# Adjacency tile 0 loaded ahead of row 0's second half of x, and a residual ahead of a shift on VectorE

## The diff under test

The load of adjacency tile 0 is asked for ahead of row 0's second half of x. ScalarE splits tile 0 before any of row 0's `nat_hi`, VectorE subtracts its residual before row 0's second statistics and interleaves the rest, and TensorE takes HIHI, HILO, LOHI for tile 0. Its four transposes wait for the first `rstd` and no longer for adjacency tile 0. Later on VectorE, row 1's second residual `a_lo` stands ahead of the second shift of norm 2.

```diff
--- before.py
+++ after.py
@@ -216,8 +216,9 @@
                 sp.dma_start(adj_raw[:, k, :], adj_t[k]).then_inc(adj_loaded[k], 16)
 
             load_x(0, 0)
+            load_adj(0)
             load_x(0, 1)
-            for k in range(T):
+            for k in range(1, T):
                 load_adj(k)
             sp.dma_start(w_sum[:, W0], l0_weight).then_inc(w_loaded[W0], 16)
             load_x(1, 0)
@@ -487,7 +488,7 @@
                     pe.matmul(proj_bank[s][b][:].rearrange("p (t d) -> p t d", d=D), two_rows[:],
                               bias_parts[:].unsqueeze(1).to_broadcast([P, HALF, D]), start=True, stop=False,
                               skip_group_check=True)
-            pe.wait_ge(adj_loaded[0], 16)
+            pe.wait_ge(rstd_ready, 1)
             for _ in range(BRIDGING_TURNS):
                 pe.transpose(ps_r[0][:, 0:P], ident[:], ident[:])
 
@@ -495,7 +496,10 @@
                 return mix(0, 0, j, k, i, start=(k == 0 and i == HIHI), stop=(k == T - 1 and i == HILO))
 
 
-            for k in range(T - 1):
+            for i in (HIHI, HILO, LOHI):
+                for j in range(J):
+                    first_mix(0, i, j)
+            for k in range(1, T - 1):
                 for i in (HIHI, LOHI):
                     for j in range(J):
                         first_mix(k, i, j)
@@ -664,9 +668,8 @@
                            ACT.Copy).then_inc(bias_high_ready, 1)
             act.wait_ge(bias_cleared, 1)
             act.activation(bias_parts[0:1, :], bias_row[0:1, :], ACT.Copy).then_inc(bias_parts_ready, 1)
-            norm_first(0, 0, range(1))
             split_adj(0)
-            norm_first(0, 0, range(1, HALF))
+            norm_first(0, 0)
             split_adj(1)
             norm_first(0, 1)
             split_adj(2)
@@ -884,16 +887,20 @@
             dve.tensor_tensor(two_rows[:], ident[:, 0:1].to_broadcast([P, P]),
                               ident[:, SQUARE:SQUARE + 1].to_broadcast([P, P]), ALU.add).then_inc(two_rows_ready, 1)
             dve.wait_ge(eps_ready, 1)
-            for b in range(J):
-                norm_stats(0, b)
-                norm_var(0, b)
-                norm_eps(0, b)
-                center(0, b * HALF)
-                center(0, b * HALF + 1)
+            norm_stats(0, 0)
+            norm_var(0, 0)
+            norm_eps(0, 0)
+            center(0, 0)
+            center(0, 1)
+            adj_rest(0)
+            norm_stats(0, 1)
             center_rest(0, 0)
-            adj_rest(0)
+            norm_var(0, 1)
             center_rest(0, 1)
+            norm_eps(0, 1)
+            center(0, 2)
             adj_rest(1)
+            center(0, 3)
             center_rest(0, 2)
             center_rest(0, 3)
             adj_rest(2)
@@ -926,8 +933,8 @@
             norm_eps(2, 1)
             norm_row(2, 0)
             norm_row(2, 1)
+            split_mixed(1, 1)
             norm_shift(2, 1)
-            split_mixed(1, 1)
             norm_row(2, 2)
             norm_row(2, 3)
             norm_rest(2, 0)
```

## What the kernel has to compute

```python
h = jnp.maximum(_layernorm(x, axis=-1), 0.0)
x = x + _L0_gnn_ref(h, adj, weight, bias)       # (adj @ h) @ weight + bias
h = jnp.maximum(_layernorm(x, axis=-1), 0.0)
x = x + _L1_gnn_ref(h, adj, adj, ...)

def _L1_gnn_ref(...):                           # gates, 3 steps
    h = x
    for _ in range(3):
        a_in = jnp.einsum('nm,bmd->bnd', in_mat, h)
        a_out = jnp.einsum('nm,bmd->bnd', out_mat, h)
        av = jnp.concatenate([a_in, a_out], axis=-1)
        z = sigmoid(_lin(av, w3_w, w3_b) + _lin(h, u3_w, u3_b))
        r = sigmoid(_lin(av, w4_w, w4_b) + _lin(h, u3_w, u3_b))
        hv = tanh(_lin(av, w5_w, w5_b) + _lin(r * h, u5_w, u5_b))
        h = (1.0 - z) * h + z * hv
    return h
```

## Baseline

| what | value |
|---|---|
| time, median of 3 runs | 147.83 us (147.73 to 147.85) |
| the profiled execution's own time | 147.76 us |
| its span on the slowest core | 146.2 us (the others 145.4 to 145.9) |
| TensorE busy | 139.2 us, 95% of the span |
| VectorE, ScalarE, GpSimd busy | 108.7, 76.9 and 29.1 us |
| granted TensorE clock of that core | 1.000 |
| chain of work that ended last, by engine | PE 79%, DVE 6%, DMA 6%, issue 3%, GpSimd 2% |
| a 128x512 residual on VectorE (L757), mean of 14 | 686 ns |

### One profiled run, no edit

One profiled execution on the slowest core, in us unless ns is written; L12 is line 12 of the kernel. 1 busy time (PEld: TensorE's weight loads), 2 busy tenths in 40 slices (PEclk: granted clock), 3 DMA queues, 4 the chain that ended last, 5 costly groups with the idle time before them and its releaser, 6 DMA issues.

```text
span 146.2 us, 2541 instructions; the slowest of 8 cores (145.4 to 146.2 us)
## 1 busy us (share of the span) xinstructions
PE 139.2 (95%) x657; PEld 116.3 (80%) x657; DVE 108.7 (74%) x231; ACT 76.9 (53%) x140; POOL 29.1 (20%) x50
## 2 busy tenths in 40 slices
PE   4999999999999999999999999999999999999970
PEld 4877888888888888888888888888888888888970
DVE  1896998899997995958588686288681794456882
ACT  3484267556875843944439542486444673144650
POOL 2313309667290050000500005000040000000000
PEclk9999999999999999999999999999999999999999
DMA  4999203930041021110211102212012111030004
GB/s 122 217 224 341 105 4 25 127 66 0 8 100 44 0 63 54 54 40 9 72 54 51 41 9 54 63 45 53 0 32 73 40 48 27 0 143 0 2 4 144
DMA packets 9746, 9.36 MB, mean 64 GB/s; under 512 B 2306, under 2 KB 6916, under 8 KB 9732
## 3 DMA queue, kind: packets, MB, share of 16 engines
q1 hardware_dynamic: 8528, 7.62, 18.4%
q0 software_dynamic: 1200, 1.57, 6.2%
q10 hardware_dynamic: 4, 0.00, 0.0%
HBM read 4.46 MB, written 1.05 MB: 38 GB/s over the span
## 4 chain that ended last, share of the span: by engine, by line
PE 79%; DVE 6%; DMA 6%; issue 3%; SPq 2%; POOL 2%; DVEq 1%; ACT 0%; POOLq 0%; ACTq 0%
PE ps_a L347 22%; PE ps_z L357 8%; PE ps_z L356 8%; PE ps_z L358 8%; PE ps_v L357 7%; PE ps_v L358 7%; PE ps_v L356 7%; DMA xs<-x 6%; PE ps_r L357 4%; PE ps_r L356 4%; PE ps_r L358 4%; DVE stats L703 1%; SPq L216 1%; DVE a_lo L757 1%; POOL rstd L279 1%
## 5 line engine op out<-in xcount | busy, mean ns | idle before, releaser
L327 POOL DMA_DIRECT2D staging<-staging x16 | 7.9, 499 | 58.4 <-DVE staging L793 58.4
L581 ACT ACTIVATE a_hi<-ps_a 128x512 fp32r<-128x512 f32 x14 | 8.4, 597 | 16.8 <-PE ps_a L347 16.8
L757 DVE TENSOR_TENSOR a_lo<-ps_a,a_hi 128x512 fp32r<-128x512 f32 x14 | 9.4, 686 | 8.4 <-ACT a_hi L581 8.4
L347 PE MATMUL ps_a<-adj_hi,nat_hi 128*128 128x512 f32 x56 | 15.6, 391 | 0.1
L347 PE MATMUL ps_a<-adj_lo,nat_hi 128*128 128x512 f32 x56 | 15.5, 393 | 0.0
L347 PE MATMUL ps_a<-adj_hi,nat_lo 128*128 128x512 f32 x56 | 15.3, 389 | 0.0
L618 ACT ACTIVATE r<-r,gate_bias 128x512 f32<-128x512 f32 x12 | 8.4, 725 | 11.9 <-DVE r L821 11.9
L821 DVE TENSOR_TENSOR r<-ps_r,hu 128x512 f32<-128x512 f32 x12 | 8.1, 687 | 8.1 <-PE ps_r L358 8.1
L844 DVE TENSOR_TENSOR v<-v,z 128x512 f32<-128x512 f32 x10 | 6.9, 694 | 8.4 <-ACT v L644 8.4
L644 ACT ACTIVATE v<-ps_v,gate_bias 128x512 f32<-128x512 f32 x10 | 6.9, 688 | 10.5 <-PE ps_v L358 10.5
L347 PEld LDWEIGHTS ps_a<-adj_hi,nat_lo 128*128 128x128 f32 x56 | 10.5, 188 | 2.2
(11 more groups left out here) (117 smaller groups left out, 339.2 us busy)
## 6 DMA issues: line engine op xcount, KB each, us to landing
staging<-staging SPq DMA_DIRECT2D x48, 32.0 KB, 1.9
outs<-xs SPq DMA_DIRECT2D x40, 32.0 KB, 1.9
xs<-x SPq DMA_DIRECT2D x4, 256.0 KB, 6.3
staging<-adj_t SPq DMA_DIRECT2D x4, 256.0 KB, 5.5
w_sum<-gate_weights SPq DMA_DIRECT2D x3, 256.0 KB, 8.3
w_sum<-gate_weights POOLq DMA_DIRECT2D x3, 256.0 KB, 5.2
w_sum<-u_weights SPq DMA_DIRECT2D x2, 256.0 KB, 8.4
staging<-staging POOLq DMA_DIRECT2D x16, 32.0 KB, 1.7
```

The costliest lines, as they stand in the source:

```text
L327: pool.dma_start(landed_square(e, (e + 2) % G), state_square(e, (e + 2) % G)).then_inc(opposite_moved[c], 16)
L347: return pe.matmul(mix_bank[q][j][:], rows[s][:, k, tile(j)], columns[:, k, :], start=start, stop=stop, skip_group_check=True)
L581: act.activation(to, sums, ACT.Copy).then_inc(a_hi_ready, 1)
L757: dve.tensor_tensor(to, sums, high.bitcast(F32), ALU.subtract).then_inc(a_lo_ready, 1)
```

## Measured

Run time stayed within half a per cent, up by 0.43%.

The change made the kernel slower: 148.36 us median of 14 runs against 147.84 of 14, ratio 1.0043 with a 95% interval of 1.0023 to 1.0063, about 0.6 us. Some executions of every kernel are lengthened by a lower granted clock on one or two cores; the ratios, and the times given for the swap of the two loads alone, are of the executions without that. The profiled execution took 148.31 us, with a span of 146.8 us on the slowest core, now core 2 (145.2 to 146.8 over the cores). TensorE is busy for 138.5 us, 94%.

The account below looks back on a forecast made before the run. The prediction took the path to run from row 1's x, landing at 12.75 us, through a nearly unbroken VectorE to the a_lo residual TensorE awaits. Sum: 147.83 + 0.12 - 0.42 = 147.53, rounded down to 147.52 us; range 147.20 to 147.85.

Parts of the forecast that it names:

- load part: Row 0's loads and first adjacency products: swapping two loads with their orders costs 0 to 0.3 us, likeliest 0.12.
- later part: VectorE, row 1's second residual ahead of norm 2's second shift: TensorE's idle 0.26 us goes away, gain 0.3 to 0.42.
- Row 1's x sets VectorE's pace, so VectorE has 1.09 us to spare: VectorE before row 1's statistics: it finished its adjacency residuals at 11.74 us and idled 1.09 us.
- The second half of x lands at 7.1 to 7.2 us, when adjacency tile 0 landed before: Row 0's second statistics: they start at about 7.1 to 7.2 us instead of 5.86.
- TensorE's earlier start is not on the path: TensorE's first product: it starts about 0.6 us sooner, but this is not on the path.
- Small waits: VectorE's adjacency residuals: small waits come in, one residual (0.65 us) is already done, so they end at 12.6 to 13.1.
- a course to the other side: TensorE pauses near 11 us, VectorE misses row 1's x by 0.5 us or more, late shift starves next product: 148.15 us.

## Afterwards

### Why the prediction was wrong

The forecast was 147.52 us, 0.2% faster, in a range of 147.20 to 147.85; the kernel became 0.43% slower. It had two parts: the later one is the residual ahead of the shift, the load part is the exchange of the two loads with the orders that go with it.

**The later part held.** It said: row 1's second residual goes ahead of a VectorE wait of 0.35 us and a shift of 0.16, TensorE's pause before the products with a_lo goes away, `nat_hi` is late but just in time, gain 0.30 to 0.42 us. With this edit alone the kernel took 147.12 us against 147.61, ratio 0.9966 (0.9948 to 0.9983), and the stretch of TensorE's work across that point, from row 0's first product of the residual a_lo with the first weight (below: its projection with a_lo) to the mix of the second of the six slots, fell from 29.8 or 29.9 to 29.3 or 29.4 us on the eight cores. The gain is 0.45 to 0.5, a little more than forecast.

**The load part was mis-sized, and with the wrong sign for the sum.** It was put at 0 to 0.3 us, likeliest 0.12. Alone it took the kernel from 147.61 to 149.08 us, ratio 1.0102 (1.0082 to 1.0122), some 1.5 us, with row 0's second half of x taken up as late as 8.14 us on one core. In the profile of the change as a whole, where it was 7.51 at the latest, the load part costs 1.07 us on the slowest core: the statistics of that half start 1.65 us later (5.86 to 7.51), and the way from there to row 0's projection with a_lo is only 0.58 us shorter (10.36 to 9.78). The step that failed is this term: the prediction let nearly all of the delay vanish in a wait of VectorE. It put the end of VectorE's adjacency residuals at 12.6 to 13.1 us; they ended at 13.64 on that core. What was wrong in it:

1. *Row 1's x sets VectorE's pace, so VectorE has 1.09 us to spare.* That was read from one core, the slowest of before, where row 1's x landed last. On the other seven cores of that profile VectorE waited 0 to 0.53 us for it, on five of them not at all. After the change no core waits there. The slack of a core that waits for one load is not a slack of the kernel, since the next slowest core hasn't got it.

2. *The second half of x lands at 7.1 to 7.2 us, when adjacency tile 0 landed before.* The statistics of that half began at 7.01 us in the mean of the cores, so the forecast was right for the mean and not for the latest core. They began at 6.28 to 7.51 us in the kernel after and up to 8.78 in other kernels with the same order of loads, against 5.61 to 6.16 before. In place of a half that all cores had by about 6.2 us came one whose landing differs by 1 to 2 us between the cores. The time is that of the slowest core, so the spread counts in full.

3. *TensorE's earlier start is not on the path, and the sum holds no pause of TensorE behind it.* The first half of this was right: products began at 7.14 us, and it was worth nothing. The second was not: TensorE waited 1.42 us for adjacency tile 2, whose split stands behind two `nat_hi` on ScalarE that wait for the root, and had no idle time from there to the projection with a_lo, which was late by 1.07 us on the slowest core. VectorE was late too, with row 1's statistics at 13.55 us instead of 12.83. With the split of tile 2 ahead of the two `nat_hi`, TensorE came to tile 2 0.81 us sooner, and 0.32 of that reached the projection.

4. *Small waits.* GpSimd's root took 1.27 or 1.28 us instead of 0.69 on four cores, the two slowest among them; the sum had no term for it. With one of VectorE's centrings put ahead of the residual that started together with the root, the root took 0.69 to 0.70 on all cores, and the way from the root to the projection fell from 7.9 to 7.3 us.

The prediction also described a course to the other side, at 148.15 us: TensorE gets the last two tiles late and pauses near 11 us, VectorE misses the landing of row 1's x by 0.5 us or more, and the late shift starves the next product. The first two came true (the pause of 1.42 us, and no core waiting for row 1's x any more), the third did not: the mix behind the products with a_lo has no idle time before it. By how much VectorE missed the landing isn't known, since nothing waits for it any more. So the mechanism of the loss had been seen, but was taken to be unlikely, with a chance of 0.13 for slower, and its first two parts alone, with the gain of the later part kept, gave 148.36 us.

The main cause of the measured outcome is the later landing of row 0's second half of x, ahead of a queue with next to no slack: statistics, root, `nat_hi`, the residuals of row 0 and of the adjacency, then row 1's statistics and TensorE's projection. With only the two loads exchanged and all orders as before, the statistics began 1.34 us later in the mean of the cores (5.88 to 7.22) and the projection 1.19 later (15.79 to 16.98), with 9.74 to 9.77 us from the one to the other on every core. The 0.15 us between the two is what slack there was: before, that way was 9.72 to 9.77 us on four cores and 9.92 to 10.36 on the others. This kernel took 148.40 and 148.62 us against 147.59. In the kernel after, the residual of tile 0 (0.68 us) fits in front of that way, which is then 9.2 to 9.5 us long where the root is short; where it is long, that gain is gone (9.76 to 9.95). The new orders under the old order of loads are worse still, 149.81 us, ratio 1.014, since VectorE then waits for tile 0 while x lies ready. Exchanging the loads therefore could win only if the second half of x had time to spare, and it had 0.6 us on one core and at most 0.3 on the others.

How much of the loss of the whole change belongs to the stretched root and to ScalarE's order can be given only in the trace, 0.57 us and 0.32 us on a core where they happen; the ratios to the kernel before with each of them mended, 1.0021 and 1.0043 against 1.0043 without, have intervals of 0.0014 to 0.002 to either side and depend on when x landed.

### What to carry to other kernels

When a change delays a load, follow what hangs on it through all engines on every core, and measure the way from its landing to the next point that all engines share. If that way has the same length on all cores, as the 9.74 to 9.77 us here, it has no slack, and a later landing comes through one to one. The chain of waits of the slowest core shows what limited that core only; before spending a slack found there, look for it on the other cores. And compute that starts sooner gains nothing while what feeds the next step starts later.

### What the runs showed of the hardware

GpSimd's reciprocal root of two elements per partition, for row 0's second half of x, took 0.69 or 0.70 us alone and 1.27 or 1.28 when VectorE's residual of 512 elements, which reads two tiles in SBUF, started 0.03 to 0.04 us behind it; the residual kept its 0.68 to 0.69. That was so on 23 core timelines of the four kernels in which adjacency tile 1's residual follows the third centring, and failed on one (start 0.04 us behind, root 0.69). Where this residual started 0.10 us or more behind the root, the root was never stretched. The Trainium skill, page "SBUF — State Buffer", section "Who interferes with whom", says that a VectorE instruction with two SBUF inputs contends with a GpSimd instruction that reads SBUF; the stretch agrees with that. By the same section the one that issues first holds the ports; here the root is the first by its start in the trace, and it is the one that grew, from 0.69 to 1.27 us. The measurement differs from that rule, unless the starts in the trace are not the order of issue, which no run here decides.

It goes the other way as well. In the kernel before, while GpSimd computed a weight's residual, VectorE's eps instruction, of two elements per partition, took 0.67, 0.31 and 0.24 us on three cores and 0.16 on the other five. The longest:

```profile
12.25 1.29 POOL L199 TENSOR_TENSOR w_lo<-w_sum,w_hi 128x512 fp32r<-128x512 f32 x1 [4.43 <-ACT w_hi L560]
...
12.89 0.67 DVE L714 SCALAR_TENSOR_TENSOR vareps<-meanvar,eps 128x2 f32<-128x2 f32 x1
```

Its end is at 13.56 us and GpSimd's at 13.54; on the other two the ends are at 14.36 and 14.34, and at 13.49 and 13.48. So each ended with GpSimd's instruction, as if it had waited for it.

Also unexpected was how far the same transfer varies between cores that run the same program: in the five kernels that ask for x's second half in third place its statistics began anywhere from 6.14 to 8.78 us, in the two that ask for it second and take it at once from 5.61 to 6.26.
